# A retention and mixture-of-experts kernel on eight cores: the residual kept token by token, norms on rows, new orders

## The diff under test

The residual now lies with tokens on the partitions and features along the row. `reto` and `ffn2` take the activations as the stationary side, so each makes 128x128 tiles; the norm sums squares on rows, scales the rows on VectorE, and turns the scaled rows with TensorE, the gain and shift being applied as the product is read. The `turn_r` products, the folds and `cbias` are gone, and of `centre` (turns of the normed input, 16 tiles) only the own tokens' two tiles are left (`own`). The residual's added biases are rows, added by GpSimd. Five products on zeros at TensorE's beginning are left out, and all five orders are new: `up` and `down` of units 0 to 3 stand earlier.

```diff
-    warm.0 warm.1 cbias/0 warm.2 warm.3 warm.4 spread.0.0/1 fold_ffn.0/2 q.0.0/3 k.0.0/4 v.0.0/5 spread.1.0/6 ...
+    spread.0.0/0 q.0.0/1 spread.1.0/2 x.0.0/3 v.0.0/4 spread.3.0/5 k.0.0/6 v.1.0/0 q.1.0/1 turn_k.0.0/2 ...
 # the end of TensorE's order
-    up.8.1/2 ffn2.3.1.1 up.8.0/4 ffn2.3.1.2 down.7/3 ffn2.3.1.3 up.9.1/6 up.9.0/5 turn_r.3.4/0 down.8/3 down.9/1
+    ffn1.3.1.1/1 ffn1.3.1.2/3 up.9.0/6 ffn2.3.1.0/5 ffn2.3.1.1 ffn2.3.1.2 ffn2.3.1.3 down.8/0 up.9.1/1 down.9/3
 # TensorE
-                elif kind == "turn_r":
-                    made.wait_taken(pe, residual_before(t, w))
-                    for i in rows_of(w):
-                        ins = pe.transpose(tile_of(to, i), tile_of(res[:, t], i), col("ident"))
                 elif kind == "spread":
-                        pe.wait_ge(rstd_ready.sem, rstd_ready.at(("turn_r", t, w)))
-                    for i in range(norm_cols(w).start // P, NT):
-                        rows = tile_of(norm_tok[:, norm_slot(t)], i) if w == 0 else rstd[:, t, w, 0, i:i + 1].broadcast_to([P, P])
-                        ins = pe.transpose(tile_of(to, i), rows, col("ident"))
+                    pe.wait_ge(normed_ready.sem, normed_ready.at(("norm", t, w)))
+                    for i in tiles_of_norm(w):
+                        ins = pe.transpose(tile_of(to, i), tile_of(norm_tok[:, norm_slot(t, w)], i), col("ident"))
 # kvtok
-                        ins = pe.matmul(to[:, i * 2 * P:(i + 1) * 2 * P], tile_of(res[:, t], 2 * g + i), kv_w[:], start=True, stop=True)
+                        ins = pe.matmul(to[:, i * 2 * P:(i + 1) * 2 * P], tile_of(normed(("spread", t, NEXT)), 2 * g + i), layer_s[:, 1, a:b], start=True, stop=True)
 # reto
-                    done(pe.matmul(to[:, c], weight("reto", l), gateT[:, seq(t, l) % 2, c], start=True, stop=True))
+                    for i in chunks_of(l):
+                        ins = pe.matmul(tile_of(to, i), tile_of(gateT[:, seq(t, l) % 2], i), weight("reto", l), start=True, stop=True)
 # ffn2
-                    done(pe.matmul(to, weight("ffn2", l, f), gelus[:, n, f, c], start=(f == 0), stop=(f == FFN - 1)))
+                    for i in chunks_of(l):
+                        ins = pe.matmul(tile_of(to, i), tile_of(gelus[:, n, f], i), weight("ffn2", l, f),
+                                        start=(f == 0 and i == first), stop=True, skip_group_check=True)
 # ScalarE
-                elif kind == "turn_r":
-                        ins = act.activation(unused[:, i - rows_of(w)[0]] if w == 4 else p, p, ACT.Square, accum_out=square_sums[:, t, w, i:i + 1])
+                elif kind == "squares":
+                    made.wait_taken(act, added_before(t, w))
+                        ins = act.activation(unused[:, n % 2, i], tile_of(res[:, t], i), ACT.Square, accum_out=square_sums[:, t, w, i:i + 1])
 # GpSimd
+                elif kind == "add":
+                    rows = res[:, t, cols_of(l)].rearrange("p (i n) -> p i n", n=P)
+                    pool.tensor_tensor(rows, rows, over(col("add_rows")[:, a:a + P], len(chunks_of(l))), ALU.add).then_inc(added_ready.sem, 1)
 # VectorE: norm, spread, kvtok
+                            ins = dve.tensor_scalar(to, rows, rstd[:, t, w, 0, i:i + 1], None, ALU.mult)
-                    taken(step, 0, dve.scalar_tensor_tensor(out=normed(step)[:, c], in0=res[:, t, c], scalar=g, in1=bank(step)[:, c],
-                                                            op0=ALU.mult, op1=ALU.mult))
+                    taken(step, 0, dve.tensor_scalar(normed(step)[:, c], bank(step)[:, c], gain_of(step[2]), shift_of(step[2]), ALU.mult, ALU.add))
-                    for b in range(2):
-                        ins = dve.scalar_tensor_tensor(out=kv_tok[:, n, at], in0=bank(step)[:, b * 2 * P:(b + 1) * 2 * P], scalar=rstd[:, t, 1, 0, at:at + 1],
-                                                       in1=bkv_rows[:], op0=ALU.mult, op1=ALU.add)
+                    taken(step, 0, dve.tensor_tensor(kv_tok[:, n, 2 * g:2 * g + 2], p, over(col("bkv_1"), 2), ALU.add))
```

More of the change, by code:

```diff
@@ L74 @@
 PE = """
[L75 to L89, removed]
@@ L90 @@
-    spread.3.3/6 down.5/1 ffn1.3.1.1/0 ffn1.3.1.2/4 down.6/2 ffn1.3.1.0/3 up.7.0/6 up.7.1/5 ffn2.3.1.0/1 ffn1.3.1.3/0
-    up.8.1/2 ffn2.3.1.1 up.8.0/4 ffn2.3.1.2 down.7/3 ffn2.3.1.3 up.9.1/6 up.9.0/5 turn_r.3.4/0 down.8/3 down.9/1
+    spread.0.0/0 q.0.0/1 spread.1.0/2 x.0.0/3 v.0.0/4 spread.3.0/5 k.0.0/6
+    v.1.0/0 q.1.0/1 turn_k.0.0/2 score.0.0.0/3645 q.3.0/0 own/2 k.1.0/1 score.0.0.1/5362 up.0.1/4 up.0.0/1
+    spread.2.0/2 gate/5 k.3.0/3 pv.0.0.0 kv.0.0/65 q.2.0/2 turn_k.1.0/0 x.1.0/3 pv.0.0.1 score.1.0.0/1456 up.1.1/0
@@ new lines @@
+    up.1.0/3 inter.0.0 score.1.0.1/1452 cw_turn/6 v.3.0/0 reto.0.0/2 up.2.0/6 kv.1.0/14 v.2.0/5 turn_k.3.0/0
+    down.0/2 up.2.1/3 acc/0 pv.1.0.0 pv.1.0.1 inter.1.0 x.3.0/1 k.2.0/4 reto.1.0/0 score.3.0.0/2356 spread.0.2/4
+    down.1/1 turn_k.2.0/0 up.3.0/6 score.3.0.1/2345 ffn1.0.0.1/1 x.2.0/0 ffn1.0.0.2/5 kv.2.0/23 kv.3.0/40 pv.3.0.0
+    ffn1.0.0.3/6 spread.1.2/2 down.2/3 pv.3.0.1 score.2.0.0/1625 ffn1.1.0.2/0 ffn1.0.0.0/4 inter.3.0
+    score.2.0.1/1624 ffn2.0.0.0/0 ffn1.1.0.1/5 ffn2.0.0.1 reto.3.0/1 up.3.1/4 ffn1.1.0.0/6 ffn2.0.0.2 ffn2.0.0.3
@@ new lines @@
+    pv.2.0.0 pv.2.0.1 inter.2.0 ffn2.1.0.0/2 spread.3.2/5 ffn1.1.0.3/1 reto.2.0/6 ffn1.3.0.3/0 ffn1.3.0.1/5
+    ffn1.3.0.2/3 ffn2.1.0.1 ffn1.3.0.0/6 ffn2.1.0.2 spread.0.1/1 ffn2.1.0.3 ffn2.3.0.0/6 ffn2.3.0.1 spread.2.2/3
+    ffn2.3.0.2 ffn2.3.0.3 ffn1.2.0.1/5 ffn1.2.0.0/0 kvtok.0.1/2 ffn1.2.0.2/1 ffn1.2.0.3/3 ffn2.2.0.0/4 up.4.0/6
+    ffn2.2.0.1 ffn2.2.0.2 ffn2.2.0.3 spread.1.1/5 up.4.1/0 spread.3.1/2 kvtok.0.0/3 kvtok.1.1/1 kvtok.1.0/4 up.5.0/5
+    down.3/6 q.3.1/3 k.3.1/2 kvtok.3.0/1 spread.2.1/4 kvs.0/3 kvs.1/0 kvtok.3.1/5 kvtok.2.1/6 up.5.1/4 kvtok.2.0/3
@@ L101 @@
-    turn_r.3.4
+    spread.0.0 q.0.0 spread.1.0 x.0.0 k.0.0 spread.3.0 base.3 score.0.0.0 own v.0.0 k.1.0 score.0.0.1 up.0.0
+    spread.2.0 q.3.0 k.3.0 up.0.1 base.0 gate x.1.0 up.1.1 q.2.0 score.1.0.0 score.1.0.1 cw_turn base.2 v.1.0 up.1.0
+    base.1 up.2.1 v.3.0 squares.0.2 up.2.0 k.2.0 x.3.0 score.3.0.0 spread.0.2 squares.1.2 score.3.0.1 x.2.0 up.3.0
+    ffn1.0.0.1 ffn1.0.0.3 ffn1.0.0.2 ffn1.0.0.0 ffn1.1.0.2 score.2.0.0 v.2.0 score.2.0.1 ffn1.1.0.1 squares.3.2
+    ffn1.1.0.0 up.3.1 squares.0.1 ffn1.1.0.3 squares.2.2 ffn1.3.0.0 ffn1.3.0.2 ffn1.3.0.1 ffn1.3.0.3 spread.0.1
@@ L102 @@
+    squares.1.1 ffn1.2.0.1 ffn1.2.0.0 squares.3.1 ffn1.2.0.3 ffn1.2.0.2 up.4.0 squares.2.1 spread.3.1 up.4.1 up.5.0
+    spread.2.1 up.5.1 score.3.1.1 v.3.1 up.6.0 x.3.1 up.6.1 up.7.0 squares.3.3 up.7.1 up.8.1 up.8.0 ffn1.3.1.0
+    ffn1.3.1.1 ffn1.3.1.2 ffn1.3.1.3 up.9.0 squares.3.4 up.9.1
 """
 DVE = """
-    stats.0 cbias stats.1 norm.0 stats.3 norm.1 stats.2 v.0.0 norm.3 turn_k.0.0 v.1.0 norm.2 v_turn.0.0 shift.3 score.0.0.0
-    v_turn.1.0 fold.1 kv.0.0 v.3.0 shift.0 fold_ffn.0 centre_w.0 score.0.0.1 turn_k.1.0 shift.2 shift.1 up.0.1 v_turn.3.0
@@ L106 @@
[L106 to L110, removed]
@@ L111 @@
-    down.2 kv.3.1 down.3 gated.3.1 up.4.1 reto.3.1 up.4.0 up.5.1 up.5.0 down.4 up.6.1 spread.3.3 up.6.0 down.5 down.6 up.7.0
-    up.7.1 down.7 ffn2.3.1.0 up.8.1 up.8.0 up.9.1 up.9.0 down.8 down.9 turn_r.3.4
+    stats.0 stats.1 norm.0.0 stats.3 norm.1.0 stats.2 norm.3.0 shift.3 centre_rows shift.0 centre_w.0 v.0.0 v.1.0
+    turn_k.0.0 q.1.0 score.0.0.0 v_turn.0.0 norm.2.0 score.0.0.1 gate up.0.0 up.0.1 shift.2 kv.0.0 turn_k.1.0
+    score.1.0.0 choose up.1.1 gated.0.0 score.1.0.1 v.3.0 shift.1 reto.0.0 v_turn.1.0 up.1.0 turn_k.3.0 kv.1.0 acc
@@ new lines @@
+    down.0 up.2.1 gated.1.0 v.2.0 up.2.0 norm.0.2 reto.1.0 score.3.0.0 down.1 turn_k.2.0 v_turn.3.0 score.3.0.1
+    norm.1.2 up.3.0 kv.2.0 spread.1.2 kv.3.0 score.2.0.0 gated.3.0 score.2.0.1 v_turn.2.0 reto.3.0 ffn2.0.0.0
+    norm.3.2 gated.2.0 spread.3.2 down.2 reto.2.0 centre_w.1 norm.0.1 norm.2.2 ffn2.1.0.0 spread.2.2 up.3.1
+    ffn2.3.0.0 norm.1.1 kvtok.0.1 norm.3.1 ffn2.2.0.0 spread.1.1 up.4.0 kvtok.0.0 kvtok.1.1 kvtok.1.0 norm.2.1 q.3.1
+    up.4.1 up.5.0 down.3 kvs.0 kvtok.3.0 kvtok.3.1 k.3.1 kvs.1 kvtok.2.1 up.5.1 kvtok.2.0 score.3.1.1 kvs.3 kvs.2
@@ L113 @@
+    v_turn.3.1 kv.3.1 gated.3.1 up.6.0 up.6.1 reto.3.1 up.7.0 down.4 up.7.1 norm.3.3 down.5 spread.3.3 up.8.0 down.6
+    up.8.1 ffn2.3.1.0 down.7 up.9.0 down.8 up.9.1 final down.9
 """
 POOL = """
-    fill.1 fill.0 fill.3 fill.2 var.0 var.1 tables x_bias var.3 q.0.0 var.2 q.1.0 score.0.0.0 score.0.0.1 q.3.0 score.1.0.0
-    score.1.0.1 score.3.0.0 turn_r.0.2 q.2.0 score.3.0.1 score.2.0.0 turn_r.1.2 turn_r.0.1 kvtok.0.1 turn_r.3.2 score.2.0.1
-    turn_r.2.2 turn_r.1.1 kvtok.0.0 kvtok.1.1 turn_r.3.1 kvtok.1.0 kvtok.3.1 q.3.1 kvtok.3.0 turn_r.2.1 kvtok.2.0
@@ L125 @@
 BANKS = banks_of(PE)
+DVE_KINDS = {"centre_w", "centre_rows", "stats", "shift", "norm", "spread", "q", "k", "v", "v_turn", "turn_k", "kv", "score", "gated", "reto", "ffn2", "kvtok",
+             "kvs", "gate", "choose", "acc", "up", "down", "final"}
```

(93 more changed lines are left out.)

248 lines of the change are left out of this document (103 added, 145 removed).

## The program it belongs to

```python
xn = layernorm(x)
return x + attention(xn) + moe(xn)

# attention: two layers, 16 heads of 8 features, no softmax, then a last norm
for i in range(2):
    q, k, v, xo = split(layer_norm(x, ln1_g[i], ln1_b[i]) @ proj_w[i] + proj_b[i], 4)
    ret = ((q @ k.T) * decay) @ v              # decay is 0 for later tokens
    x = x + (ret * silu(xo)) @ reto_w[i] + reto_b[i]
    h = layer_norm(x, ln2_g[i], ln2_b[i])
    x = x + gelu(h @ ffn1_w[i] + ffn1_b[i]) @ ffn2_w[i] + ffn2_b[i]
return layer_norm(x, lnf_g, lnf_b)

# moe: 8 experts of 256 hidden features, the best two of each token, and a shared one of 512
y = sum(cw[:, e] * ((silu(x @ w1[e].T + b1[e]) * (x @ w3[e].T + b3[e])) @ w2[e].T + b2[e]) for e in range(8))
return y + shared(x)
```

## Where the time went without the edit

| what | us |
|---|---|
| time, median of 3 runs (lowest, highest) | 157.44 (156.71, 158.03) |
| span of the profiled core (slowest of 8; the others from 153.3) | 156.8 |
| TensorE busy: products (PE) | 144.7 (92%) |
| TensorE weight loads (PEld), overlapping the products | 101.0 (64%) |
| VectorE, ScalarE, GpSimd busy | 89.6, 77.9, 52.5 |
| first real product begins, after the first rows landed and were normed | 11.2 |
| ten matmul records on zeros ahead of it (L953) | 6.2 |
| `fold`, `fold_rows` and `cbias` products (L961 0.7, L975 0.6, L955 0.3) | 1.6 |
| TensorE's share of the chain of work that ended last | 79% |

### One profiled run, no edit

How to read it: one execution, slowest core, us unless ns; L and a number is a source line. 1 busy time by engine, 2 the same in 40 slices (tenths; PEclk the granted TensorE clock), 3 DMA queues, 4 the chain that set the end, 5 groups by cost and what they waited for, 6 DMA issues and landing times.

```text
span 156.8 us, 5641 instructions; the slowest of 8 cores (153.3 to 156.8 us)
## 1 busy us (share of the span) xinstructions
PE 144.7 (92%) x2334; PEld 101.0 (64%) x2334; DVE 89.6 (57%) x236; ACT 77.9 (50%) x187; POOL 52.5 (33%) x66
## 2 busy tenths in 40 slices
PE   6919999997789899999999999999999999999990
PEld 2316766765648666557856555654658888999980
DVE  1889279397679451458891524062446947662263
ACT  0301498788632493256878312806375221468930
POOL 8995965011362330330704300170425510020020
PEclk9995799999999999999999999999999999999999
DMA  4999942331001030000000000000012234237001
GB/s 136 221 300 344 317 107 71 71 84 56 4 20 54 5 70 5 0 4 4 6 2 0 4 4 0 0 4 2 0 33 52 86 105 119 85 102 201 0 4 33
DMA packets 5369, 10.66 MB, mean 68 GB/s; under 512 B 856, under 2 KB 1760, under 8 KB 5344
## 3 DMA queue, kind: packets, MB, share of 16 engines
q1 hardware_dynamic: 5040, 9.96, 21.9%
q10 hardware_dynamic: 304, 0.34, 1.2%
HBM read 7.80 MB, written 0.13 MB: 51 GB/s over the span
## 4 chain that ended last, share of the span: by engine, by line
PE 79%; DMA 6%; issue 4%; DVE 4%; SPq 3%; ACT 3%; DVEq 0%
PE banks L1160 11%; PE banks L1132 11%; PE banks L1124 10%; PE banks L1169 6%; PE banks L1071 6%; PE banks L1092 5%; PE banks L1001 5%; PE banks L1018 5%; DMA res<-in_x 4%; PE banks L1106 3%; PE banks L1177 3%; PE banks L992 3%; PE banks L1116 2%; PE banks L1057 2%; PE banks L968 2%
## 5 line engine op out<-in xcount | busy, mean ns | idle before, releaser
L843 DVE TENSOR_TENSOR scores<-banks,decays_s 128x512 f32<-128x512 f32 x27 | 17.0, 683 | 11.4 <-PE banks L1071 11.4
L570 ACT ACTIVATE gelus<-banks,biases 128x512 f32<-128x512 f32 (+1 forms) x20 | 12.6, 645 | 18.5 <-PE banks L1124 18.4
L539 POOL TENSOR_TENSOR scores<-scores,decays_s 128x512 f32<-128x512 f32 x9 | 11.4, 1271 | 26.4 <-ACT scores L570 26.3
L1160 PE MATMUL banks<-xT,unit_s 128*128 128x256 f32 x80 | 20.0, 383 | 0.0
L1132 PE MATMUL banks<-gelus,layer_s 128*128 128x512 f32 (+1 forms) x40 | 19.3, 565 | 0.0
L520 POOL TENSOR_SCALAR var_eps<-square_sums 128x4 f32<-128x4 f32 (+1 forms) x10 | 2.0, 202 | 47.5 <-ACT banks L605 34.2
L1124 PE MATMUL banks<-rows_n,layer_s 128*128 128x512 f32 (+1 forms) x40 | 17.9, 558 | 0.0
L1160 PEld LDWEIGHTS banks<-xT,unit_s 128*128 128x128 f32 x80 | 14.7, 190 | 2.2 <-issue 0.5
L667 ACT ACTIVATE silus<-banks,small 128x256 f32<-128x256 f32 x20 | 9.2, 473 | 13.7 <-PE banks L1160 13.6
L1001 PE MATMUL banks<-rows_n,layer_s 128*128 128x512 f32 (+1 forms) x30 | 15.7, 632 | 0.0
L1071 PE MATMUL banks<-q_heads,kT 32*64 32x128 f32 x576 | 11.8, 279 | 2.5 <-issue 2.5
(11 more groups left out here) (129 smaller groups left out, 253.4 us busy)
## 6 DMA issues: line engine op xcount, KB each, us to landing
unit_s<-in_units SPq DMA_DIRECT2D x10, 384.0 KB, 3.4
layer_s<-in_layer_w SPq DMA_DIRECT2D x2, 576.0 KB, 10.6
res<-in_x SPq DMA_DIRECT2D x4, 256.0 KB, 7.1
q_heads<-qT SPq DMA_DIRECT2D x16, 64.0 KB, 2.4
v_turned<-v_tok SPq DMA_DIRECT2D x8, 128.0 KB, 2.4
layer_s<-in_layer_w SPq DMA_DIRECT2D x2, 256.0 KB, 8.3
small<-in_small SPq DMA_DIRECT2D x1, 508.0 KB, 10.5
decays_s<-in_decays SPq DMA_DIRECT2D x1, 256.0 KB, 7.4
```

Of the source, the lines that this page charges most:

```text
L539: pool.tensor_tensor(mine, mine, over(decays_s[:, QUADS - 1], 2 * SIDES), ALU.mult).then_inc(masked.sem, 1)
L570: return act.activation(to, source, func, **more).then_inc(made.done[made.bank(step, j)], 1)
L843: taken(step, r, dve.tensor_tensor(scores[:, score_slot(step), r], p, over(decays_s[:, r], 2 * SIDES), ALU.mult))
L1160: ins = pe.matmul(to[:, n * OWN:(n + 1) * OWN], unit_s[:, u % UP_RING, a:a + P], xnT, start=True, stop=True)
```

## Expected

TensorE was taken to bound the kernel: 5.6 + 2.3 + 2.8 + 1.6 - 2.2 = 10.1 us less gave 147.3, and 1.2 us for norm chain and clock made 148.5 us, 8 in 10 between 144.8 and 153.0.

## On the chip

New time over old: 0.9899, so faster.

The changed kernel takes 155.9 us (median of 20 runs, 155.17 to 158.58) against 157.63 us before (20 runs); the ratio is 0.9899, 95% interval 0.987 to 0.9928. That is 1.7 us less, where 148.5 us was forecast. The profiled execution of the changed kernel took 156.9 us, 1.0 above its median.

What follows compares the result with a forecast made beforehand.

Steps and rivals of the forecast that it cites:

- TensorE bounds the kernel, so what it no longer does comes off the end: From 50 to 150 us, TensorE busy 99.51 of 100; removed work shortens the time if other engines still feed it.
- The other way round: Last layer and layer 0 norms: some eight waits of 1.3 us, clock 1 us; 158.5 us; slower by over 1% 0.06.
- The sum of removed work, 10.1 us: On TensorE: residual turns 5.6, input turns 2.3, folds 2.8, smaller folds 1.6, less 2.2 for 14 added turned tiles.
- `reto` and `ffn2` in 128-column tiles cost the same: New tile shape, same columns: 0.135 us per 128-column tile against 0.134 per such width before, so nothing counted.
- The zeros set nothing, and the clock may cost a little: Products on zeros, before the first norm at 11.2 us, set nothing directly; without them the clock may stay low somewhat longer.
- The longer chain of the norms and fewer products to cover it, 1.2 us with the clock: Residual to next products: one more VectorE pass, fewer experts' products as cover in the last layer; 1.2 us including clock.

## Review

### Why the prediction missed the size of the gain

The direction was right, faster, and the size wrong: 148.5 us (144.8 to 153.0) was forecast and 155.9 measured, 1.7 us less than before where 8.9 (157.44 - 148.5) were expected.

**TensorE bounds the kernel, so what it no longer does comes off the end.** True of the kernel before (busy 99.5 of 100 us from 50 to 150), not of the changed one, where it is busy 96.35. TensorE's waits behind its first product grew from 0.8 to 8.1 us on core 0, and over the eight cores from 0.2 to 3.0 us to 6.1 to 8.4. The condition "as long as it is still fed" carried the whole sum and was given 1.2 us, clock included. This is the step that failed; the next one is a term of the wrong size. (The other way round was forecast as a sum too, 147.3 us with eight waits of 1.3 and 1 for the clock; that makes 158.7 us, not 158.5. Waits of that size at the norms did not come.)

**The sum of removed work, 10.1 us.** Too large by about 2.6 us. Turned tiles were priced at a group's busy time, 0.155 us. Turning each of the 36 residual tiles three times in the kernel before cost 7.4 us for 72 more, 0.10 each. At 0.11, which is also the spacing of such groups in the trace (0.44 us for four), the turns are 4.0 us, the 14 input turns and the 14 new ones cancel, and the folds are about 3.6 (the first eight records took 1.7 at half rate; the other 14 of that kind 1.5; 0.4 for the wide ones): about 7.5 us. Busy times of short groups overlap their neighbours and do not add up.

**`reto` and `ffn2` in 128-column tiles cost the same.** Right in the main: `ffn2` 19.3 us before and 18.1 after, `reto` 4.7 and 4.8.

**The zeros set nothing, and the clock may cost a little.** Right in the main. With five tiny products on zeros in their stead the median kernel time was 155.24 us (ratio 0.9888, against 0.9899 without), and two cores ended at 147.5 us with TensorE idle until about 11 us. With the large ones back it was 154.88 (four runs from 152.15 to 156.17), which leaves a small effect open. The changed kernel's first products do run at half rate (two records of a 512-column product take 2.05 us at 12.7 us and 1.02 at 19.1 on core 3), but so did the kernel before between 10 and 20 us (granted clock 0.66).

**The longer chain of the norms and fewer products to cover it, 1.2 us with the clock.** The wrong place. With GpSimd's additions of the biases cut to one column of each tile, VectorE's row norms fell from 14.1 to 9.1 us of busy time and the waits at the products behind them went, but the ratio only moved from 0.9899 to 0.9877 (0.9803 to 0.9952), within the intervals.

**The main cause that the prediction did not have: TensorE ran out of instructions.** They are loaded by DMA while the kernel runs, in 16 KB packets, and the waits that the profile puts down to no other engine stand at multiples of 256 instructions from each other (768 between the two longest). The new order puts three steps of 32 small products in a row (64 matmul records each), and 384 KB of expert weights are issued 1.4 us ahead of them. TensorE then stops between two products for 1.33 to 2.15 us on all eight cores, and on three of them the granted clock falls behind it (0.68 over 5.4 us on the slowest). Issuing that one load behind these products, with TensorE's order untouched, took the kernel to 152.52 us, ratio 0.9734 (0.9677 to 0.9791): 2.6 us below the changed kernel, with the wait at 0.49 to 1.05 us and no such fall of the clock. (The copies of q, which stood behind that load in the queue, are issued 3.4 us ahead of the small products then and not 1.0; their share was not separated.) Keeping the small products apart instead gave 154.54 us (0.9845, 0.9782 to 0.9907), since it uncovered another wait of 0.9 us. So the load's part in the wait is shown, and the traces show how it acts. With zeros put at or near TensorE's beginning, which shifts the ends of the blocks, the two kernels' sixteen cores part cleanly: where the instruction packet started 0.9 to 1.1 us ahead of the issue of the weights (ten cores) there was no wait, and where it started 2.5 to 3.2 us behind it (six cores) there was one of 1.6 to 2.2 us. In the changed kernel it started 2.5 to 3.3 us behind on all eight. What stays open is why the clock falls on some of the waiting cores and not on others.

**What is left.** Of 7.5 us, 4.2 come out once the load is moved (157.63 us times 1 - 0.9734), and TensorE still waits 5.6 to 5.9 us behind its first product on each core. Of the 7.2 us that the forecast missed (8.9 less 1.7), 2.6 are thus the size of the sum, 2.6 the load, and about 2 what lies beyond the 1.2 us that were allowed. What took these last 3.3 us (7.5 less 4.2) is argued from the trace alone. At the beginning the folds had filled waits: TensorE now waits 1.0 us for ScalarE's first read and, in the changed kernel on core 0, 2.4 us for the copy of q to land, work removed ahead of a landing that does not come sooner. At the end the last `down` waits 1.2 us for its hidden values. Against them stands a shorter end, since VectorE has 0.42 us to do behind the last product and had 1.5 (0.43 + 0.62 + 0.42).

### What to carry to other kernels

Price removed products by the spacing of their groups' starts, not by busy time, and ask of each whether it filled a wait. When small products are packed side by side, look at what the DMA engines carry at that moment: the engine's own code has to come through them, and a wait put down to "issue" in the middle of a step, at the same instruction on every core and a multiple of 256 instructions from the next such wait, is its mark. Move the large load before reordering the products, and judge by the slowest core: a wait of 2 us can cost more than itself when the clock falls behind it on a few cores.

### What the hardware showed that was not expected

- A stop for code of up to 2.15 us, at one instruction of the stream on all cores, and gone on six of eight cores when five large products on zeros, twenty instructions, are put ahead of it (on four of eight with five small ones): the place in the stream, and not only the amount of work, decides which cores stop.
- The stops for code stand 256 instructions or a multiple of it apart, in the kernel before as well (at 956, 1211, 1467 and 1723 there, up to 1.50 us long). In the kernels with zeros the long one came only on the cores where one 16 KB packet of code started behind a 384 KB load of weights.
- The PEclk column is 1.00 in a stretch that visibly runs at half rate. On core 3 of the changed kernel, in the stretch of 10 to 18 us, a 512-column product takes 2.05 us; after 19 us the same takes 1.02:

```profile
10.00:18.00 8.00, 6.39 (x17) 3.88 (x18) 6.19 (x33) 3.80 (x5) 7.30 (x10) 1.00 0.98 314
```

```profile
12.69 2.05 PE L1004 MATMUL banks<-rows_n,layer_s 128*128 128x512 f32 x2 [0.96 <-ACT rows_n L589]
...
19.11 1.02 PE L1004 MATMUL banks<-rows_n,layer_s 128*128 128x512 f32 x2
```

  TensorE had done nothing before it; read the rate of a first stretch from the durations.
- VectorE's scaling of a 128x128 tile of rows takes 0.28 us alone and up to 1.31 us beside GpSimd's additions, and taking 5 us of such delay off VectorE moved the kernel by 0.3 us, within the intervals.
